# Two small attentions of a vision tower: scores by row and by key, division after the weighted sums

**Trace summary.** One profiled execution on the slowest core, in us unless ns is written; L12 is line 12 of the kernel. 1 busy time (PEld: TensorE's weight loads), 2 busy tenths in 40 slices (PEclk: granted clock), 3 DMA queues, 4 the chain that ended last, 5 costly groups with the idle time before them and its releaser, 6 DMA issues.

```text
span 130.1 us, 3385 instructions; the slowest of 8 cores (126.5 to 130.1 us)
## 1 busy us (share of the span) xinstructions
PE 107.1 (82%) x1469; PEld 71.2 (55%) x1469; DVE 68.9 (53%) x176; ACT 56.7 (44%) x106; POOL 33.4 (26%) x52
## 2 busy tenths in 40 slices
PE   6878899319907999998899979998889958999941
PEld 1553897215605966555577756565486545544420
DVE  5007014504601015369999578883723777694991
ACT  4003205105201060369788299963506342756810
POOL 8302880000000000039000000000199999100200
PEclk9999999955896557999999999999999999999998
DMA  3999999899960000000000000000000000000001
GB/s 82 220 283 315 183 115 134 133 360 418 284 240 14 0 0 0 0 8 0 0 5 0 5 8 0 5 0 0 0 8 0 5 0 0 5 0 3 0 0 34
DMA packets 2335, 9.32 MB, mean 72 GB/s; under 512 B 572, under 2 KB 1100, under 8 KB 1868
## 3 DMA queue, kind: packets, MB, share of 16 engines
q1 hardware_dynamic: 2320, 9.11, 28.2%
HBM read 9.00 MB, written 0.11 MB: 70 GB/s over the span
## 4 chain that ended last, share of the span: by engine, by line
PE 58%; DVE 16%; issue 9%; ACT 9%; DMA 5%; SPq 1%; DVEq 0%
PE banks L567 10%; PE banks L729 8%; PE banks L658 7%; PE banks L777 5%; DMA x_and_tok_w<-in_emb_dram 5%; PE banks L689 4%; ACT hidden L957 3%; PE banks L225 3%; PE banks L840 2%; PE banks L641 2%; PE banks L741 2%; PE banks L241 2%; PE banks L214 2%; PE banks L624 1%; DVE ln_xn L113 1%
## 5 line engine op out<-in xcount | busy, mean ns | idle before, releaser
L567 PE MATMUL banks<-zeros 128*128 128x512 bf16 x126 | 34.5, 406 | 1.2 <-DVE zeros L1030 1.2
L1107 DVE TENSOR_TENSOR hidden<-hidden,weights_by_expert 128x864 f32<-128x864 f32 (+1 forms) x22 | 21.4, 1024 | 3.8 <-ACT hidden L957 3.7
L957 ACT ACTIVATE hidden<-banks 128x864 f32<-128x864 f32 (+1 forms) x22 | 18.0, 866 | 4.2 <-PE banks L729 4.0
L567 PEld LDWEIGHTS banks<-zeros 128*128 128x128 bf16 x126 | 11.6, 103 | 13.0 <-issue 1.7
L1319 POOL TENSOR_SCALAR pack_ffn_f<-pack_ffn_f,w_inverse 128x192 f32<-128x192 f32 (+1 forms) x6 | 4.2, 720 | 31.6 <-DVE ln_xn L113 31.6
L729 PE MATMUL banks<-z_by_head,w_by_row 17*128 17x144 f32 x256 | 11.2, 301 | 1.4 <-ACT hidden L957 1.4
L576 ACT ACT_TABLE_LOAD x9 | 11.5, 1283 | 0.9 <-PEq L1513 0.7
L1301 POOL TENSOR_TENSOR expert_exp<-expert_scores,best 128x320 f32<-128x320 f32 x2 | 1.5, 728 | 38.0 <-ACT expert_scores L937 37.9
L729 PEld LDWEIGHTS banks<-z_by_head,w_by_row 17*128 17x128 f32 x256 | 8.7, 184 | 4.6 <-ACT hidden L957 3.8
L777 PE MATMUL banks<-hidden,pack_w_f 128*16 128x144 f32 x256 | 9.9, 287 | 0.0
L777 PEld LDWEIGHTS banks<-hidden,pack_w_f 128*16 128x16 f32 x256 | 6.3, 96 | 2.7 <-issue 1.3
(11 more groups left out here) (177 smaller groups left out, 172.2 us busy)
## 6 DMA issues: line engine op xcount, KB each, us to landing
pack_ffn_f<-in_pack_ffn_f_dram SPq DMA_DIRECT2D x1, 1760.0 KB, 25.8
pack_attention_f<-in_pack_attention_f_dram SPq DMA_DIRECT2D x1, 1452.5 KB, 28.0
w_by_row<-in_w_rows_dram SPq DMA_DIRECT2D x4, 256.0 KB
pack_w_f<-in_pack_w_f_dram SPq DMA_DIRECT2D x1, 1024.0 KB, 21.0
pack_qkv_f<-in_pack_qkv_f_dram SPq DMA_DIRECT2D x1, 594.0 KB, 8.4
pack_sums_f<-in_pack_sums_f_dram SPq DMA_DIRECT2D x1, 592.0 KB, 10.8
pack_choice_f<-in_pack_choice_f_dram SPq DMA_DIRECT2D x1, 512.0 KB, 12.1
x_and_tok_w<-in_emb_dram SPq DMA_DIRECT2D x1, 504.0 KB, 6.4
```

What stands on the lines that cost most here:

```text
L567: nc.tensor.matmul(ps[:, bank, :], zeros[:, 0:128], zeros[:, :], start=True, stop=True)
L957: nc.scalar.activation(hidden[:, at:at + width].rearrange("p (b n) -> p b n", b=banks), ps[:, bank:bank + banks, 0:run], ACT.Gelu_apprx_ta ...
L1107: nc.vector.tensor_tensor(own, own, weights, ALU.mult).then_inc(mult_done, 1)
```

**Timings so far.**

| what | us |
|---|---|
| time, median of 2 runs (130.63 to 131.76) | 131.2 |
| profiled execution, its own time | 131.89 |
| its span, slowest core | 130.1 |
| spans of the 8 cores | 126.5 to 130.1 |
| busy in the span: TensorE, its weight loads | 107.1, 71.2 |
| busy: VectorE, ScalarE, GpSimd | 68.9, 56.7, 33.4 |
| loaded from HBM | 9.00 MB, most of it before 40 us |

**Reference program.**

```python
# 36 tokens an image, 192 wide, 12 heads of 16
qkv = (x @ w_qkv).reshape(B, N, 3, H, hd)                       # first attention
emb_k = tab_vk[idx_v] + tab_hk[idx_h]                           # by relative position
emb_v = tab_vv[idx_v] + tab_hv[idx_h]
attn = (einsum('bhqd,bhkd->bhqk', q, k) + einsum('bhqd,qkd->bhqk', q, emb_k)) * scale
attn = softmax(attn, axis=-1)
out = einsum('bhqk,bhkd->bhqd', attn, v) + einsum('bhqk,qkd->bhqd', attn, emb_v)
out = out @ w_proj + b_proj
# then layers of experts; then the second attention: rotary q and k, causal mask,
# one sink logit for each head in the softmax, and x + rezero * projection; then a quantised ffn
```

**Patch.**

- Scores are made twice: with queries on the partitions (VectorE takes only each row's greatest from them) and with keys on the partitions. From the second, TensorE subtracts the greatest by a product of the broadcast row maxima with minus the identity (`lower`); ScalarE takes the exponentials from PSUM straight into what the weighted sums read.
- The weighted sums carry one more column, the sum of the exponentials; VectorE divides behind them (`divide`), and what is turned is the divided sums, 3 or 2 transposes a group in place of 6.
- The class products run as four row tiles of 32x32 for each class, from the tables as loaded; GpSimd's block matrices go.
- Mask and sinks of the second attention are loaded as float32 for both layouts (`row_mask1`, `key_mask1`) and enter by products with the identity. The values are laid out by group.
- The loads of the first packs are written out one by one, and the values, masks and fillers stand elsewhere in TensorE's order.

```diff
+    S_BANK, T_BANK = 0, 4
+    U_BANK, TURN_BANK = (0, 1), (2, 3)
...
+            self.nc.gpsimd.memset(self.pt[p][:, HEADS * TOK:], 1.0).then_inc(self.padded, 1)
+    def rows(self, bb, n):
+        return slice(QW * bb, QW * bb + n)
+    def scores(self, pe, p, fresh):
+        if p > 0:
+            pe.wait_ge(self.topped, p)
         for g in range(HG):
             for bb in range(PER):
                 at = g * NT + (p * PER + bb) * TOK
                 for j in range(4):
                     last = self.nc.tensor.matmul(
+                        self.ps[self.rows(bb, QW), self.S_BANK + j, g * self.keys:g * self.keys + TOK],
+                        self.QT[HP * j:HP * (j + 1), at:at + QW], self.KT[HP * j:HP * (j + 1), at:at + TOK],
+                        start=fresh, stop=True, skip_group_check=True)
         last.then_inc(self.scored, 1)
+    def scores_by_key(self, pe, p):
+        if p > 0:
+            pe.wait_ge(self.exp_ready, p)
         for g in range(HG):
             for bb in range(PER):
+                at, to = g * NT + (p * PER + bb) * TOK, (p * HG + g) * TOK
                 for j in range(4):
+                    self.nc.tensor.matmul(self.ps[self.rows(bb, TOK), self.T_BANK + j, to:to + TOK],
+                                          self.KT[HP * j:HP * (j + 1), at:at + TOK],
+                                          self.QT[HP * j:HP * (j + 1), at:at + TOK], start=False, stop=False,
+                                          skip_group_check=True)
+    def lower(self, pe, p):
+        pe.wait_ge(self.topped, p + 1)
+        for j in range(4):
+            for g in range(HG):
+                to = (p * HG + g) * TOK
+                for bb in range(PER):
+                    q = self.rows(bb, TOK)
+                    at = j * HG + g
+                    last = self.nc.tensor.matmul(
+                        self.ps[self.rows(bb, self.keys), self.T_BANK + j, to:to + TOK],
+                        self.top[q, p, at:at + 1].to_broadcast([TOK, self.keys]), self.minus_ident[q, :],
+                        start=False, stop=True, skip_group_check=True)
+        last.then_inc(self.lowered, 1)
+    def weighted_sums(self, pe, p):
+        pe.wait_ge(self.exp_ready, p + 1)
+        for g in range(HG):
+            for j in range(4):
+                h, at = 4 * g + j, (j * HG + g) * TOK
+                for bb in range(PER):
+                    k = self.rows(bb, self.keys)
+                    last = self.nc.tensor.matmul(
+                        self.ps[self.rows(bb, QW), self.U_BANK[p], h * self.width:(h + 1) * self.width],
+                        self.pt[p][k, at:at + QW], self.va[k, p, h, :], start=True, stop=True)
         last.then_inc(self.summed, 1)
+    def turn(self, pe, p):
+        pe.wait_ge(self.divided, p + 1)
+        for n in range(HEADS * self.kept // self.block):
+            last = self.nc.tensor.transpose(self.ps[0:self.block, self.TURN_BANK[p], n * 128:(n + 1) * 128],
+                                            self.un[p][:, n * self.block:(n + 1) * self.block], self.ident[:, :])
+        last.then_inc(self.turned, 1)
+    def greatest(self, dve, p):
         dve.wait_ge(self.scored, p + 1)
+        self.nc.vector.reduce_max(
+            self.top[:, p, :].rearrange("q (j g) -> q j g", j=4),
+            self.ps[:, self.S_BANK:self.S_BANK + 4, 0:HG * self.keys].rearrange("q j (g k) -> q j g k", g=HG),
+            AX.X).then_inc(self.topped, 1)
+    def exponentials(self, act, p):
+        act.wait_ge(self.lowered, p + 1)
+        self.nc.scalar.activation(
+            self.pt[p][:, 0:HEADS * TOK].rearrange("k (j n) -> k j n", j=4),
+            self.ps[:, self.T_BANK:self.T_BANK + 4, p * HG * TOK:(p + 1) * HG * TOK], ACT.Exp).then_inc(
+                self.exp_ready, 1)
+    def divide(self, dve, p):
+        dve.wait_ge(self.summed, p + 1)
+        sums = self.ps[:, self.U_BANK[p], 0:HEADS * self.width].rearrange("q (h x) -> q h x", h=HEADS)
+        last = self.width - 1
+        self.nc.vector.reciprocal(self.den[:, p, :].unsqueeze(2), sums[:, :, last:last + 1]).then_inc(self.inverted, 1)
+        dve.wait_ge(self.inverted, p + 1)
+        self.nc.vector.tensor_tensor(self.un[p][:, :].rearrange("q (h x) -> q h x", h=HEADS), sums[:, :, 0:self.kept],
+                                     spread(self.den[:, p, :], 2, self.kept), ALU.mult).then_inc(self.divided, 1)
+    def copy_turned(self, eng, copy, p, dst):
+        eng.wait_ge(self.turned, p + 1)
+        n = HEADS * self.kept // self.block
+        copy(dst[0:self.block, :, group(p)].rearrange("f n (b t) -> f n b t", t=TOK),
+             self.ps[0:self.block, self.TURN_BANK[p], 0:n * 128].rearrange(
+                 "f (n b t) -> f n b t", n=n, b=PER)[:, :, :, 0:TOK]).then_inc(self.turned_copied, 1)
+    def await_sums(self, eng):
+        eng.wait_ge(self.turned_copied, GROUPS)
...
                 def values(xnT, w, done):
-                    for b in range(IMAGES):
-                        for odd in range(2):
-                            for a in range(2):
+                    nc.tensor.matmul(ps[:, VBANK, 0:GROUPS * E], zeros[:, 0:128], zeros[:, 0:GROUPS * E], start=True,
+                                     stop=False, skip_group_check=True)
+                    for p in range(GROUPS):
+                        for a in range(2):
+                            for bb in range(PER):
+                                at = (p * PER + bb) * TOK
                                 last = nc.tensor.matmul(
-                                    ps[QW * odd:QW * (odd + 1), VBANK, VCOL + b * EC:VCOL + (b + 1) * EC], xnT[:, a, b * TOK:b * TOK + QW],
-                                    w[:, a, odd * EC:(odd + 1) * EC], start=a == 0, stop=a == 1)
+                                    ps[QW * bb:QW * bb + TOK, VBANK, p * E:(p + 1) * E], xnT[:, a, at:at + TOK],
+                                    w[:, a, :], start=False, stop=a == 1, skip_group_check=True)
                     last.then_inc(done, 1)
-                def by_classes(matrices, src, bank, done):
-                    for n, (cols, to) in enumerate(zip(position_classes(src), position_classes(head_columns(bank)))):
-                        last = nc.tensor.matmul(to, matrices[:, n, :], cols, start=n == 0, stop=n == CLASSES - 1,
-                                                skip_group_check=True)
+                def by_classes(tables, src, bank, done):
+                    quads = [slice(HP * j, HP * (j + 1)) for j in range(4)]
+                    cols = [position_classes(src[q, :]) for q in quads]
+                    to = [position_classes(head_columns(bank)[q, :]) for q in quads]
+                    for n in range(CLASSES):
+                        for j, q in enumerate(quads):
+                            last = nc.tensor.matmul(to[j][n], tables[q, n, :], cols[j][n], start=n == 0,
+                                                    stop=n == CLASSES - 1, skip_group_check=True)
                     last.then_inc(done, 1)
-                pe.wait_ge(tables_spread, KEYS_SPREAD)
+                def clear_scores_by_key(bank):
+                    nc.tensor.matmul(ps[:, bank, 0:GROUPS * HG * TOK], zeros[:, 0:128], zeros[:, 0:GROUPS * HG * TOK],
+                                     start=True, stop=False, skip_group_check=True)
                 pe.wait_ge(base_ready, 1)
-                by_classes(key_classes, base[:, :], 6, q0_classed)
-                stay_warm(3, 7)
+                await_pack(pe, "keys0")
+                by_classes(held["key_tables"], base[:, :], 6, q0_classed)
+                values(xnT0, held["wv0"], v0_done)
+                pe.wait_ge(pads0, 1)
                 pe.wait_ge(k0_ready, 1)
                 pe.wait_ge(q0_ready, 2)
-                attn0.scores(pe, 0)
-                values(xnT0, held["wv0"], v0_done)
-                attn0.scores(pe, 1)
-                pe.wait_ge(attn0.shifted, 1)
-                stay_warm(2, attn0.BANK[0] + 3)
+                attn0.scores(pe, 0, True)
+                for j in range(3):
+                    clear_scores_by_key(attn0.T_BANK + j)
+                pe.wait_ge(v0_ready, 1)
+                clear_scores_by_key(VBANK)
+                attn0.scores_by_key(pe, 0)
+                attn0.lower(pe, 0)
+                attn0.scores(pe, 1, True)
+                attn0.scores_by_key(pe, 1)
+                attn0.lower(pe, 1)
+                pe.wait_ge(v0_classes, 1)
+                pe.wait_ge(attn0.padded, GROUPS)
+                for p in range(GROUPS):
+                    attn0.weighted_sums(pe, p)
+                stay_warm(2, 5)
                 for p in range(GROUPS):
                     attn0.turn(pe, p)
-                    stay_warm(2, attn0.sums_bank(p))
-                    pe.wait_ge(v0_ready, 1)
-                    pe.wait_ge(tables_spread, ROWS_SPREAD)
-                    attn0.weighted_sums(pe, p)
-                    stay_warm((4, 2)[p], (0, 5)[p])
                 await_pack(pe, "sums0")
```

(151 more changed lines are left out.)

129 lines of the change are left out of this document (37 added, 92 removed).

**After the run.** The edit cost 7.4% of the run time.

The changed kernel takes 140.79 us (median of 11 runs, 140.02 to 142.12), the kernel before 131.27 us on the same chip (10 runs, 130.53 to 131.83). The ratio is 1.0739, 95% interval 1.0699 to 1.078: 9.5 us slower. The profiled core's span is 138.6 us, the eight cores have 135.1 to 138.6 us, with a mean granted clock of 0.877 to 0.896 (before 0.930 to 0.944).

What follows compares the result with a forecast made beforehand. TensorE was taken to bound the first attention, with instruction stalls behind bulk loads; no such stall in the second. 131.2 + 0.7 (first attention) - 1.7 (second) = 130.2 us, range 126.5 to 134.2.

Steps and rivals of the forecast that it cites:

- that third wait: First attention: one more TensorE stall for instructions, or longer ones, holding the weighted sums until the loads end near 40.5 us.
- 0.8, 1.8 and 2.9: Second attention, us: first of two mask terms 0.8, scores and lowering 1.8, masks and the second group 2.9.
- The instruction waits: First attention: two issue pieces of 4.82 and 3.84 us read as TensorE waiting for instructions behind the bulk loads.
- strongest way to the slower side: A third stall as long as the second, 3.84 us, with the clock at half behind it: 134.5 us.
- What stands behind the last wait: First attention: exponentials 0.6, sums 0.7, division 0.8, turn/copy 1.0, classes 2.5, copy 0.9, projection 3.5, perhaps scores 1.2; end near 51.7.
- The base of the first attention: TensorE bounds the first attention at 16.8 to 51.0 us; the change was added to that end.
- +0.7: First attention: ends near 51.7 us, 0.7 us later, as the wait eats the class gain.
- 1.7 us less: Second attention: no such stall; the new chain from the fold at 97.97 us reaches the quantising 1.7 us earlier.
- the forecast's own terms: Second attention: values 1.5, masks 0.8 and 1.5, scores/lowering 1.8, masks/second group 2.9, exponentials 0.6, sums 0.6, division 0.7, turn/copy/projection 1.5.
- 1.3 were booked: Second attention: exponentials 0.6 and division 0.7 us, counted as steps of the new chain.

**Why the prediction was wrong.**

The forecast was 130.2 us, a small gain within 2%, with a range to 134.2; measured were 140.8.

**The main cause.** Subtracting the greatest by TensorE needs a second set of scores, by row, only to find it, then the subtraction products and, in the second attention, masks by row: 96 matmuls a group more, all on the engine that sets the end. (One float32 product counts as two matmuls here, as in the profile.) With this part alone taken out of the changed kernel (queries of the second attention scaled down so that unshifted exponentials stay finite) it took 127.7 us, 13 us less, and was faster than the kernel before. 7.8 us of that are in the first attention, 4.9 in the second. The kernel before takes the greatest as well, on VectorE, with 2.3 us in the chain of its second attention and none in the first, so TensorE's way is some 10 us dearer, an estimate. Against that stands the gain of the class products, 3.0 us when they alone were changed; the rest of the change costs about 2.7 us by the same estimate.

In the first attention the added matmuls reach one block of instructions further: the waits for instructions add up to 6.1 us before, 10.9 in the changed kernel and 6.8 without the greatest (medians of the cores). That is 4.1 of the 7.8 us. The prediction counted these products and that third wait, but priced too low what they do to the chain: in the second attention 5.5 us for the first masks by row, the first group's scores and subtraction, and the same of the second group (0.8, 1.8 and 2.9), where 7.6 were measured on the profiled core (1.07, 2.21 and 4.30).

**The instruction waits: right.** The prediction read 4.82 and 3.84 us without a semaphore as TensorE waiting for instructions behind the bulk loads, and expected a third wait that ends near 40.5 us. There are three, of 6.09, 2.20 and 3.32 us, 128 matmuls apart, and the last ends at 40.3. The prediction's strongest way to the slower side, a third long wait with the clock at half behind it, at 134.5 us, is what came (3.32 us, half clock until 49.0), but at 140.8. With the later loads held back the waits shrank to 1.6 us in the changed kernel, which took 132.7 us, and the kernel before took 120.6.

**What stands behind the last wait: mis-sized.** The prediction put 0.7 us for weighted sums there and 11.2 us in all; the sums took 5.12 and the whole 13.5 (40.63 to 54.16 gives it). That is the size of the sums in the kernel before, 0.58 us for 45 matmuls of one group, whose loads have 32 columns and go to four places of the array. In the new form a load has 64 columns and there are only two places: 96 matmuls take 2.78 us at full clock (second attention, 17 columns moving, with the loads held back) and 5.12 at half (first attention, 32 columns), and both groups' sums come behind the wait, not one. Which of the differences makes them slow is not shown: no run changed the columns of a load or the places alone. The projection was cheaper than booked, 2.18 us for 3.5, as the clock was back.

**The base of the first attention.** The sum started from 51.0 us, the end on the profiled core, the slowest. On the median core it was 48.5. The changed kernel ends it at 54.2 on its profiled core and 53.3 on the median one. The loads, too, let the last wait end earlier on the median core of the changed kernel, at 39.3 us. With the forecast's 11.2 us behind it the stage would end there at 50.5, so what looked like +0.7 against a late core is +2.0 against the median; the other 2.8 of the 4.8 us are what stands behind the last wait.

**The second attention: the wrong sign.** Forecast was 1.7 us less, measured 4.3 more (23.0 for 18.7, medians). The 1.7 does not follow from the forecast's own terms: they add up to 11.9 us, from the start of the folding product at 97.97 to 109.9, which is 3.5 us before the last projection's end in the kernel before (113.4). By its terms the forecast would have been lower still, 128.4 us. From the end of the folding product to the last projection the forecast had 11.9 us; the profiled core took 18.5 (101.91 to 120.37), against 14.7 before. The excess of 6.6 us is: sums 4.04 for 0.6; second group from its masks to its subtraction 4.3 for 2.9; turns and projections 2.15 for 1.5; fillers of 1.40, which the forecast left out; the rest in small steps, less the exponentials and the division, which hide behind TensorE (1.3 were booked). And both groups now leave together: the last add waits 1.77 us for VectorE to finish the first group, which before was done while TensorE still worked on the second.

**The clock: not foreseen.** In the second attention TensorE ran at full clock before. Now the granted clock falls to 0.50 (1.2 GHz) at 113.9 us on the slowest core, behind mostly narrow products since 106.9 us with short waits among them (busy 0.72, 0.58 and 0.81 from 110 to 113 us), and stays there until 120.7. With sixteen matmuls on zeros put in as fillers it stayed up through the sums on seven of eight cores, these took 2.91 us on the core read, and the kernel took 141.2 us, no less: the fillers cost what the clock gave back. Masks in bfloat16, in one pass, took 2.7 us off the chain and the kernel took 141.3 us; the clock fell six microseconds earlier on the slowest core, and the sums took 4.2 to 5.3 us on every core, for 3.0 to 4.3. And in the changed kernel itself a core whose clock fell only as its sums ended still took 22.4 us for this attention, 3.6 more than before. So the clock does not explain the loss by itself, but it hid the gain of the lighter masks.

**Still open.** How the 13 us split between the products themselves, the waits for their instructions and the clock was not separated. With the later loads held back the waits were nearly gone, and the first attention still lost 4.0 us; but then the clock was at half for 6.9 to 10.3 us of it on every core of the changed kernel, and at no time of it behind 18 us in the kernel before. Nor was the new form of the sums tried against the old one in the same place, nor the kernel before without its own greatest.

**What to carry to other kernels.**

When an engine issues many small instructions while bulk loads run, count its instructions as well as its time: each 256 of TensorE's cost a wait of up to 7 us here, and holding back loads that nobody needed yet was worth 8 to 10 us in both kernels. Moving steps of a chain that alternates between engines onto TensorE pays only if the new products are priced in their own form (columns loaded, tile positions) and at the clock that they will get. Time the parts of a change apart: the class products in row tiles alone gave 3.0 us, which the rest buried.

**What the runs showed of the hardware.**

- Instruction waits fall at fixed counts on the slowest cores: 218 or 219, 345 or 347, 475 matmuls in two kernels whose programs differ. Of 6.09, 2.20 and 3.32 us, 0.54 and 1.04 us were left when the loads were held back.
- TensorE can lose its clock without a long wait: in the second attention the clock fell from 1.00 to 0.50 at 113.9 us, in a microsecond in which TensorE was busy throughout, with 40 small matmuls; in the three before it was busy 0.72, 0.58 and 0.81, with no wait above 0.7 us. With loads held back the same happened in the first attention at 27.2 us, behind waits of 0.54 and 0.69 us.
- Narrow float32 matmuls in tiles differ by form: 48 score products in four row tiles took 0.57 to 0.66 us, 48 subtraction products in two took 0.98, and 96 weighted sums 2.78, with loads of 64 columns, all at full clock.
